# A recommender head on one core: transposed scores between feature halves, gate logits in four column groups, gate rows by fp32r, and a sum that moves to GpSimd

## The diff under test

It has five parts.

- In stage 1 the transposed scores of round r + 1 are made between the two halves of `add_features(r)`, no longer behind both. The first block's copies, transposes and splits move into round 9 and 10, beside other work, and the transposed features of chunk 0 go to the banks of `z_ps`. In the last pass of stage 1 the maximum, the division and the placing move up by two or three tiles, and both weight splits stand ahead of the copy of the second block.
- The hidden layers of the four heads get room of their own (heads 0 and 1 in `h1`, 2 and 3 in `hid_b`, which is the space of `w2raw`), and the logits of all four are made together after unit 8: 12 matmuls, the four heads side by side in four groups of array columns. The first native weights and expert 0's `h1` now wait for the logits.
- The gate row is split into a high part (partitions 0 to 7) and a low part (32 to 39) of one fp32r tile; `sel` has a one in both places, and the row is spread by one fp32r matmul, 128 rows deep.
- The addition into `rep` goes from DVE to POOL (`join_expert`). In POOL's queue it stands just ahead of the load for the unit seven after `ADD_SLOT`.
- ACT's wait ahead of chunk 1's first gate hidden layer is for the split of the last expert's `h1`, no longer for the last sum of chunk 0.

```diff
@@ -136,7 +137,7 @@
-    {gate_at(c) + n: c for c in range(NCH)} for n in (2, 2 * H + 1, 2 * H + 2, 2 * H + 3, 2 * H + 4))
+    {gate_at(c) + n: c for c in range(NCH)} for n in (2 * H, 2 * H + 1, 2 * H + 2, 2 * H + 3, 2 * H + 4))
@@ -188,14 +189,15 @@
-pick = sb("pick", [E, P])
+sel = sb("sel", [P, E])
+pick = sb("pick", [P, P], F32R)
-gateT = sb("gateT", [E, CHUNK])
+gateT = sb("gateT", [P, CHUNK], F32R)
@@ -309,8 +314,12 @@
-def turned_feat(g):
-    return feat_ps[:, g, 0:KU * P]
+def hidden(head, m):
+    return (h1, hid_b)[head // 2][:, HT * (head % 2) + m, :]
+def turned_feat(b, g):
+    return (z_ps if b < CB else feat_ps)[:, g, 0:KU * P]
@@ -356,8 +365,20 @@
+    def join_expert(c, q):
+        n = E * c + q
+        if q == 0:
+            pool.wait_ge(rep_zeroed, c + 1)
+        pool.wait_ge(gated_ready, n + 1)
+        if n:
+            pool.wait_ge(rep_added, n)
+        nc.gpsimd.tensor_tensor(rep[:, :, :], rep[:, :, :], h2[:, :, :], ALU.add).then_inc(rep_added, 1)
+        if u - AHEAD - RAW - 1 in ADD_SLOT:
+            join_expert(*ADD_SLOT[u - AHEAD - RAW - 1])
@@ -378,10 +399,14 @@
-                pool.wait_ge(params_ready, 1)
+                pool.wait_ge(logits_ready, 1)
+    for s in range(SLOTS - AHEAD - RAW - 1, SLOTS):
+        if s in ADD_SLOT:
+            join_expert(*ADD_SLOT[s])
+    join_expert(NCH - 1, E - 1)
@@ -438,7 +463,7 @@
-                             turned_feat(g).rearrange("p (k n) -> p k n", k=KU),
+                             turned_feat(b, g).rearrange("p (k n) -> p k n", k=KU),
@@ -453,9 +478,12 @@
     def read_h1(c, q, half, ms):
-        if ms[0] == 0 and before is not None:
-            if is_native(*before):
+        if ms[0] == 0 and (q == 0 or before is not None):
+            if q == 0:
+                act.wait_ge(logits_ready, c + 1)
+            elif is_native(*before):
@@ -468,23 +496,26 @@
-            else:
-                act.wait_ge(logits_ready, H * (c + 1))
-        for m in ms:
-            read_tile(panel_of(c, "c", q), m, h2[:, m, :], N1 + HT * q + m, True)
-    def read_gate(c, head, ms):
-        if ms[0] == 0:
-            if head:
-                act.wait_ge(logits_ready, H * c + head)
-            read_tile(panel_of(c, "g", head), m, h2[:, m, :], N1 + N2 + HT * head + m, False)
+            read_tile(panel_of(c, "c", q), m, h2[:, m, :], N1 + HT * q + m, True)
+    def read_gate(c, head, ms):
+        if ms[0] == 0 and head % 2 == 0:
+            if not c:
+                act.wait_ge(params_ready, 1)
+            elif head == 0:
+                act.wait_ge(h1_ready, h1_count(c - 1, E - 1, 1))
+            else:
+                wait_unit_used(act, unit_of(c - 1, "c", E - 1, 1))
+        for m in ms:
+            read_tile(panel_of(c, "g", head), m, hidden(head, m), N1 + N2 + HT * head + m, False)
@@ -513,22 +544,26 @@
     for r in range(FIRST_ROUNDS + 1):
-        sum_rows(r, range(0, 4))
+        exp_at, place_at = (2, 4) if r == FIRST_ROUNDS else (4, 7)
+        sum_rows(r, range(0, exp_at))
-        sum_rows(r, range(4, 7))
+        sum_rows(r, range(exp_at, 5 if place_at > 5 else place_at))
+        if r == BLOCK_ROUNDS + 1:
+            copy_rows(0)
+        sum_rows(r, range(5, place_at))
-        sum_rows(r, range(7, ROUND_TILES))
-        if r == FIRST_ROUNDS:
-            split_hi(0)
-        if r and r % BLOCK_ROUNDS == 0:
-            copy_rows(r // BLOCK_ROUNDS - 1)
-        if r == FIRST_ROUNDS:
-            split_hi(1)
-        if r and r % BLOCK_ROUNDS == 0:
+        sum_rows(r, range(place_at, ROUND_TILES))
+        if r == BLOCK_ROUNDS + 1:
-                features_hi(r // BLOCK_ROUNDS - 1, g)
+                features_hi(0, g)
+    split_hi(0)
+    split_hi(1)
+    copy_rows(1)
+    for g in range(2):
+        features_hi(1, g)
@@ -572,7 +607,12 @@
+    nc.vector.memset(gateT[:, :].bitcast(F32), 0.0)
+    dve.wait_ge(ident_ready, 1)
+    nc.vector.tensor_tensor(sel[:, :], ident[:, 0:E], ident[:, LOW:LOW + E], ALU.add).then_inc(preset, 1)
+    dve.wait_ge(preset, 1)
@@ -626,21 +666,24 @@
-                                turned_feat(g).rearrange("p (k n) -> p k n", k=KU),
+                                turned_feat(b, g).rearrange("p (k n) -> p k n", k=KU),
     def split_h1(c, q, half):
-        if n:
+        if n and q == 0:
+            dve.wait_ge(logits_ready, c + 1)
+        elif n:
-            dve.wait_ge(params_ready, 1)
+            dve.wait_ge(logits_ready, 1)
@@ -653,21 +696,15 @@
-        nc.vector.tensor_copy(pick[:, :], ident[0:E, q:q + 1].to_broadcast([E, P])).then_inc(pick_ready, 1)
+        nc.vector.tensor_copy(pick[:, :], sel[:, q:q + 1].to_broadcast([P, P])).then_inc(pick_ready, 1)
     def add_expert(c, q):
-        if q == 0:
-            dve.wait_ge(rep_zeroed, c + 1)
-        else:
-            dve.wait_ge(rep_added, n)
-        dve.wait_ge(gated_ready, n + 1)
-        nc.vector.tensor_tensor(rep[:, :, :], rep[:, :, :], h2[:, :, :], ALU.add).then_inc(rep_added, 1)
@@ -720,7 +757,11 @@
-        nc.vector.tensor_copy(gateT[:, :], turn_ps[0:E, 0:CHUNK]).then_inc(gateT_ready, 1)
+        nc.vector.tensor_copy(gateT[0:E, :], turn_ps[0:E, 0:CHUNK]).then_inc(gateT_hi_ready, 1)
+        dve.wait_ge(gateT_hi_ready, c + 1)
+        nc.vector.tensor_tensor(gateT[LOW:LOW + E, :], turn_ps[0:E, 0:CHUNK], gateT[0:E, :].bitcast(F32),
+                                ALU.subtract).then_inc(gateT_ready, 1)
@@ -747,29 +788,31 @@
     for r in range(FIRST_ROUNDS + 1):
+        max_at, norm_at = (2, 3) if r == FIRST_ROUNDS else (3, 5)
-        score_tiles(r, range(1, 3))
+        score_tiles(r, range(1, max_at))
-        if r > BLOCK_ROUNDS and r % BLOCK_ROUNDS == 1:
+        if r == BLOCK_ROUNDS + 2:
-                features_lo(r // BLOCK_ROUNDS - 1, g)
-        score_tiles(r, range(3, 5))
+                features_lo(0, g)
+        score_tiles(r, range(max_at, norm_at))
-        score_tiles(r, range(5, ROUND_TILES))
+        if r == BLOCK_ROUNDS + 1:
+            copy_rows(0)
+        score_tiles(r, range(norm_at, ROUND_TILES))
-        if r == FIRST_ROUNDS:
-            split_lo(0)
-        if r and r % BLOCK_ROUNDS == 0:
-            copy_rows(r // BLOCK_ROUNDS - 1)
+    split_lo(0)
+    copy_rows(1)
-        features_lo(CB - 1, g)
+        features_lo(1, g)
@@ -863,13 +906,18 @@
-    def add_features(r):
+    def add_features(r, between=None):
-            pe.wait_ge(feat_ready, 2 * b)
+            pe.wait_ge(rows_a, b)
+            pe.wait_ge(rows_b, b)
+            if b > CB:
+                pe.wait_ge(feat_ready, 2 * b)
+            if i and between is not None:
+                turn_scores(between)
@@ -886,7 +934,7 @@
-                last = nc.tensor.transpose(turned_feat(g)[:, P * k:P * k + P], rows[:, KU * g + k:DM:KT],
+                last = nc.tensor.transpose(turned_feat(b, g)[:, P * k:P * k + P], rows[:, KU * g + k:DM:KT],
@@ -899,15 +947,16 @@
-    def gate_logits(c, head):
-        pe.wait_ge(z_read, tiles(panel_of(c, "g", head), MT - 1))
-        if head == 0 and c:
+    def gate_logits(c):
+        pe.wait_ge(z_read, tiles(panel_of(c, "g", H - 1), MT - 1))
+        if c:
-            last = nc.tensor.matmul(logit_ps[32 * head:32 * head + E, :], gW2_sb[:, HT * head + m, :],
-                                    h2[:, m, :], start=(m == 0), stop=(m == HT - 1),
-                                    tile_position=(0, 32 * head))
+            for head in range(H):
+                last = nc.tensor.matmul(logit_ps[32 * head:32 * head + E, :], gW2_sb[:, HT * head + m, :],
+                                        hidden(head, m), start=(m == 0), stop=(m == HT - 1),
+                                        tile_position=(0, 32 * head))
@@ -948,14 +997,16 @@
+    turn_scores(0)
     for r in range(FIRST_ROUNDS):
-        turn_scores(r)
-        add_features(r)
-        if r % BLOCK_ROUNDS == BLOCK_ROUNDS - 1:
-            turn_features(r // BLOCK_ROUNDS)
+        if r == BLOCK_ROUNDS:
+            turn_features(0)
+        add_features(r, r + 1 if r + 1 < FIRST_ROUNDS else None)
+    turn_features(1)
@@ -963,10 +1014,8 @@
-        for c in range(NCH):
-            head, odd = divmod(s - gate_at(c) - 2, 2)
-            if not odd and 0 <= head < H:
-                gate_logits(c, head)
+        if s in GATE_LOGITS:
+            gate_logits(GATE_LOGITS[s])
```

More of the change, by code:

```diff
@@ L29 @@
 WIN = 30
+LOW = 32
 ZB = 4
@@ L213, in rec_kernel @@
         D_i, D_f = (w2_flat[0:NBLK, P * (E + n):P * (E + n + 1)] for n in (2, 3))
+        hid_b = w2raw[:, :, :, :].rearrange("p a k n -> p (a k n)")[:, 0:KT * CHUNK].rearrange("p (t n) -> p t n", t=KT)
         prm = h1[:, 0, 0:2 * P].rearrange("p (a n) -> p a n", a=2)
@@ L276, in rec_kernel @@
         gate_turned = sem("gate_turned")
+        gateT_hi_ready = sem("gateT_hi_ready")
         gateT_ready = sem("gateT_ready")
@@ L692, in gate_copy @@
             def gate_copy(c):
-                dve.wait_ge(logits_ready, H * (c + 1))
+                dve.wait_ge(logits_ready, c + 1)
```

## The computation

```
scores  = einsum('bld,d->bl', x, aw); scores = where(x.sum(-1) != 0, scores, -inf)
feature = einsum('bl,bld->bd', softmax(scores), x)         # x: 512 x 64 x 768, fp32
g_h     = relu(feature @ gW1[h] + gb1[h])                  # 4 heads, 768 -> 384
gate    = softmax(g_h @ gW2[h] + gb2[h])[own head D]       # 384 -> 8 experts
h1      = relu((feature @ eW1[e] + eb1) * inv1 + bn1_b)    # 8 experts, 768 -> 768
h2      = relu((h1 @ eW2[e] + eb2) * inv2 + bn2_b)         # 768 -> 384
rep     = einsum('be,ebo->bo', gate, h2)
out     = softmax((rep @ hW + hb)[own head D])             # 384 -> 2
```

## Baseline

| what | value |
|---|---|
| median of 3 runs (lowest, highest) | 641.28 us (637.69, 642.2) |
| profiled execution, its span | 635.31 us, 633.5 us |
| mean granted TensorE clock | 0.939 of full speed |
| busy: PE, DVE, ACT, POOL | 84%, 76%, 72%, 13% |
| chain that ended last: PE, DVE, ACT | 56%, 15%, 2% |
| bytes read | 167.32 MB, mean 264 GB/s |

### One profiled run, no edit

One profiled execution on the slowest core, in us unless ns is written; L12 is line 12 of the kernel. 1 busy time (PEld: TensorE's weight loads), 2 busy tenths in 40 slices (PEclk: granted clock), 3 DMA queues, 4 the chain that ended last, 5 costly groups with the idle time before them and its releaser, 6 DMA issues.

```text
span 633.5 us, 11310 instructions
## 1 busy us (share of the span) xinstructions
PE 534.6 (84%) x4207; PEld 424.0 (67%) x4207; DVE 482.3 (76%) x957; ACT 453.9 (72%) x1007; POOL 81.1 (13%) x118
## 2 busy tenths in 40 slices
PE   0466564564799999999999989999999999999994
PEld 0112111211578878777878778888889999999994
DVE  6888868989897988788999996464365666567563
ACT  5888858989798798888998994544455555565551
POOL 0000000000112111201111111111111221221200
PEclk9976766968899999999999999999999999999998
DMA  8999996999989989998899734454544555656520
GB/s 317 400 364 401 401 381 246 380 384 404 404 327 359 354 308 388 337 386 311 321 352 366 280 112 150 133 169 146 153 128 143 183 183 171 174 182 182 160 71 0
DMA packets 52338, 168.05 MB, mean 265 GB/s; under 512 B 4796, under 2 KB 5040, under 8 KB 52284
## 3 DMA queue, kind: packets, MB, share of 16 engines
q1 hardware_dynamic: 36012, 100.88, 42.2%
q0 software_dynamic: 16128, 66.07, 32.0%
q10 hardware_dynamic: 144, 0.39, 0.3%
HBM read 167.32 MB, written 0.00 MB: 264 GB/s over the span
## 4 chain that ended last, share of the span: by engine, by line
PE 56%; DVE 15%; issue 4%; ACT 2%; ACTq 0%; DVEq 0%
PE z_ps L819 15%; PE z_ps L820 14%; PE z_ps L821 14%; DVE prod_out L593 7%; PE feat_ps L876 6%; DVE wlo L581 4%; PE z_ps L850 3%; PE turn_ps L908 2%; PE turn_ps L900 1%; ACT whi L397 1%; DVE h L666 1%; DVE h_hi L646 1%; ACT copy_out L412 1%; PE turn_ps L921 0%; DVE rep L670 0%
## 5 line engine op out<-in xcount | busy, mean ns | idle before, releaser
L593 DVE CUSTOM_DVE_ANT_0 prod_out<-xring,aw_bc 128x768 bf16<-128x768 f32 x256 | 232.7, 946 | 5.0 <-DMA xring<-in_r_x_dram 4.6
L412 ACT ACTIVATE copy_out<-xring 128x768 bf16<-128x768 f32 x256 | 212.4, 831 | 7.0 <-DMA xring<-in_r_x_dram 6.1
L581 DVE TENSOR_TENSOR wlo<-wraw,whi 128x1152 fp32r<-128x1152 f32 x106 | 143.4, 1353 | 92.7 <-ACT whi L397 92.7
L819 PE MATMUL z_ps<-feat_hi,whi 128*128 128x256 f32 x720 | 208.0, 289 | 4.1 <-DVE feat_lo L628 2.2
L821 PE MATMUL z_ps<-feat_hi,wlo 128*128 128x256 f32 x720 | 203.7, 283 | 0.0
L820 PE MATMUL z_ps<-feat_lo,whi 128*128 128x256 f32 x720 | 203.7, 283 | 0.0
L397 ACT ACTIVATE whi<-wraw 128x1152 fp32r<-128x1152 f32 x106 | 122.8, 1159 | 70.1 <-PE z_ps L821 70.0
L819 PEld LDWEIGHTS z_ps<-feat_hi,whi 128*128 128x128 f32 x720 | 138.1, 192 | 11.2 <-issue 6.4
L820 PEld LDWEIGHTS z_ps<-feat_lo,whi 128*128 128x128 f32 x720 | 138.1, 192 | 0.0
L821 PEld LDWEIGHTS z_ps<-feat_hi,wlo 128*128 128x128 f32 x720 | 138.0, 192 | 0.0
L876 PE MATMUL feat_ps<-xring,pwin 128*32 128x384 f32 x1024 | 119.2, 617 | 16.4 <-ACT pwin L430 16.4
(11 more groups left out here) (87 smaller groups left out, 335.7 us busy)
## 6 DMA issues: line engine op xcount, KB each, us to landing
xring<-in_r_x_dram SPq DMA_DIRECT2D x128, 768.0 KB, 7.8
wraw<-in_L_rec_eW_dram POOLq DMA_DIRECT2D x90, 576.0 KB, 4.4
wraw<-in_L_rec_gW_dram POOLq DMA_DIRECT2D x16, 576.0 KB, 5.7
w2raw<-in_L_rec_eW_dram POOLq DMA_DIRECT2D x6, 576.0 KB, 8.0
aw_bc<-in_L_rec_aw_dram ACTq DMA_DIRECT2D x1, 384.0 KB, 5.4
w2raw<-in_L_rec_gW_dram SPq DMA_DIRECT2D x1, 48.0 KB
h<-in_L_rec_eb_dram SPq DMA_DIRECT2D x1, 24.0 KB
h<-in_L_rec_bn_g_dram SPq DMA_DIRECT2D x1, 24.0 KB
```

Of the source, the lines that this page charges most:

```text
L412: nc.scalar.activation(copy_out[:, t % 2, :], xring[:, r % RING_ROUNDS, j, i, :], ACT.Copy, accum_out=rowsum[:, r % 2, t:t + 1]).then_inc( ...
L581: nc.vector.tensor_tensor(wlo[:, split_slot(u), :, :], wraw[:, raw_slot(u), :, :], whi[:, split_slot(u), :, :].bitcast(F32), ALU.subtract) ...
L593: nc.vector.tensor_tensor_reduce(out=prod_out[:, t % 2, :], in0=xring[:, r % RING_ROUNDS, j, i, :], in1=aw_bc[:, :], scale=1.0, scalar=0.0 ...
L819: nc.tensor.matmul(psum_tile, w_hi, a_hi, start=first, stop=False)
```

## A guess before measuring

Limits considered: stage 1's stalls, PE's stream, DVE's queue from 292 to 380 us. Terms summed to -28.5 us against the profiled 635.31 us, giving 606.8 us profiled and 612.8 us median with 5.97 us carried over; range 602 to 624 us.

## On the chip

New time over old: 0.9583, so faster.

The changed kernel takes **613.13 us** (median of 4 runs, 612.37 to 613.81) against 639.69 us in the same session (4 runs, 637.69 to 642.2): ratio 0.9583 [0.954, 0.9625], 26.6 us less. The forecast was 612.8 us, 602 to 624. The profiled executions stand closer together, 613.81 against 635.31 us, spans 612.0 against 633.5: 21.5 us.

The account below looks back on a forecast made before the run.

Parts of the forecast that it names:

- the stall: Stage 1: DVE's wait for the transposed scores, and its wait at the block's copy, go whole, -16.8 us.
- x's charge: Stage 1: x arrives late for the shorter rounds, +1 us, with bounds 0 and +6.5.
- my -0.5 to +1.5: Stage 1's last pass, first tile to unit 0: change from 15.2 us taken as 0, between these bounds.
- The first rival: Stage 1: x becomes the limit, +6.5 us instead of +1, 618 us; chance 0.15.
- Gate logits: PE's stream: 12 logit matmuls of a chunk in four column groups take 1.4 us, -7.0 us, bounds 0 and -8.1.
- Gate rows: PE's stream: one fp32r matmul of 0.2 us replaces 0.71 us, about 12 rows count, -6.0 us, bounds -4.9 and -7.1.
- The addition on POOL: Additions moved off DVE, three counting from 292 to 380 us: 0 taken, between -2.9 and a loss of +2.2 to +7.3.
- The second rival: DVE stands still while POOL adds, +2.2 to +7.3 us, near 617 us; chance 0.22.
- a cover: Where PE is the limit, DVE's idle time (12 us in 78, 48 in 133) already hides the addition's 0.96 us.
- The end: PE's last wait for product and addition: the addition is 0.7 to 2.4 us longer on POOL, +1.0 us.
- The edge of chunk 1: Chunk 1's first hidden layer no longer waits for the last sum: PE's 0.75 us goes, -0.7 us.
- the step from profile to median: Whole kernel: median of three runs lay 5.97 us above the profiled execution, carried over to the changed kernel.

Follow-up runs that it names:

- half-row run: Changed kernel with DVE's score products and ACT's row sums reading 384 of 768 columns, x's loads and feature matmuls kept: 603.31 us (one run).
- run with fp32 rows: Changed kernel with the gate row again by one fp32 matmul, 8 rows deep, without the low part: 620.79 us, ratio 0.9718.

## Review

### Why the prediction was right, and where it was wrong

That the time came out within 0.4 us is luck. The profiled execution took 613.81 us, 7.0 us more than the sum's 606.8; and the median lies 0.7 us *below* it, where I had put it 5.97 above. The two errors cancel. The direction and most of the mechanisms were right; against the profiled execution I had -28.5 us, and the two spans give -21.5.

- **Stage 1: the stall right, x's charge mis-sized.** The stall went whole, and undoing it alone costs 8.6 us. But unit 0 came 11.4 us earlier and not 15.8, so that x cost 1 + 4.4 = 5.4 us instead of the 1 charged. The last pass begins at 139.74 us, 2.0 later than charged, and then takes 17.6 us to unit 0 instead of 15.2, outside my -0.5 to +1.5, by the waits for x inside it (0.35, 1.87 and 0.16 us). In all DVE's waits for x grew from 4.6 to 10.5 us, the others mostly behind the small loads (34.05 to 44.27) and ahead of the last pass (1.35). The half-row run shows that x and not DVE sets that end. The first rival, given 0.15, came true for most of its 6.5 us: I took the rate of an undisturbed window, without the twelve small loads that the same queue issues behind round 3, though spreading them gave back only 1.0 us.
- **Gate logits: right.** 1.41 us for 12 matmuls, as worked out from the feature matmuls. From unit 0 to the first native matmul the gain grew from 11.4 to 14.1 us, 2.7 for chunk 0's four heads against 3 counted. In chunk 1 the distance from the last gate row of chunk 0 to its own first (424.89 to 488.02 us before, 413.53 to 470.91 in the run with fp32 rows) shrank by 5.75 us, 0.75 of it the edge below: 5.0 against 4 counted.
- **Gate rows: right, a little low.** 0.12 us, the best end of the range; 7.1 to 8.6 us instead of 6.0. The reading of 0.71 us ends at the start of the next matmul and misses 0.1 us behind it: a row saves 0.70 us and not 0.5. That about 12 rows count was right.
- **The addition on POOL: wrong.** Zero was charged; it costs 5.4 us. The second rival (0.22) is what happens, and its sign came true: DVE stands still, two of 256 score products grow to 2.17 us, and splits, casts and penalties wait as well. Where a score product runs as POOL starts, it is first POOL that waits, 2.42 to 2.49 us where it takes 1.80 to 1.87 otherwise. But the held score products cost nothing, and the 1.34 us at the DVE-limited stretch lie below the rival's 2.2 to 7.3; the larger part fell where I had called DVE's idle time a cover, and PE waited for what stood behind a held split or cast. Some 1.5 us of it in the profiled execution are the clock's, which does not fall behind every such wait. The rule of the Trainium skill, SBUF — State Buffer, § Who interferes with whom, was right in sign. Beside the estimate of 1.69 us that the prediction made from the Trainium skill, GPSIMD Engine Reference, § 3.1, stands a measured 1.80 to 1.87.
- **The end: mis-sized.** +1.0 was charged; from the last gate row to the end it is 2.3 us longer. The addition is 0.8 us longer there, and the head logits lost 1.2 us to the clock, which the prediction hadn't thought of.
- **The edge of chunk 1: right.** The wait of 0.75 us is gone.

Added up, the parts as measured (-11.4 for stage 1, -7.7 for the logits, -8.6 for the rows, -0.75 for the edge, +6.1 for the addition with the end) give -22.4 us against the spans' -21.5, so that no large part is left without a name.

The other half of the luck is the step from profile to median. I carried +5.97 us over, from three runs; with the fourth it is 4.4, and the new kernel has -0.7. The kernel before was profiled in an execution of 635.31 us, faster than all of its 31 timed runs. The 27 of them in the three later sessions tell more: its time goes, with some scatter, with the mean granted clock. The four at 0.939 or 0.94 took 636.27, 637.55, 638.06 and 638.22 us, the six at 0.925 took 639.65 to 641.17, the one at 0.921 took 642.98. With scores behind the features again the same is seen (620.85 us at 0.934, 626.79 at 0.921), while the changed kernel with the addition on DVE takes 607.6 to 608.19 us at 0.937 to 0.95 without order. That fits: features of 5.35 us, at a granted clock of 0.50, instead of 4.42, at 0.62, delayed DVE's maximum, and now delay nobody. So the change seems to have taken away a dependence on the clock as well, worth up to 5 us in the median, which no step of the prediction contains. This is read from how runs go together; no run here sets the clock of stage 1 by itself, and it stays open.

### What to carry to other kernels

When a stall is removed, price the next limit by its worst stretch and not by its best one, and look for what else stands in that queue. Work given to GpSimd is not free for DVE: ask which DVE instruction stands behind it, what that one's reader does, and count that wait also where DVE has idle time. Measure the step from profile to median anew for the changed kernel instead of carrying it over: here it went from +4.4 to -0.7 us.
